# Leaving out the constant products between TensorE's real work where no next batch's front runs

## The chip, the cores and the metric

The kernel runs on 1 core of one Trainium2 chip. The metric is the device time of one launch in microseconds (us), lower is better. The median of the runs before is 1230.06 us, from 1229.4 to 1231.27 in 3 runs.

## The reference, cut to what matters

The input x is 8 batches of 750 tokens by 128 features, all float32. Three layers follow one another:

```python
# tokenizer: 5 neighbouring tokens side by side, a product with W, relu, batch norm over all batches
xc = concatenate([x[:, i:i + 746, :] for i in range(5)], axis=-1)
h = relu(einsum('btf,of->bto', xc, W) + b)
h = gamma * (h - mean(h)) * rsqrt(var(h) + EPS) + beta          # 8 x 746 x 128
# attention with one head on the normalised h
h = h + softmax(q @ k.T) @ layernorm(h)
# top-16 attention with 8 heads of 16 on the normalised h
y = layernorm(h); y = y + conv3(y) + pos_b
q, k, v = split(y @ qkv_w.T + qkv_b)                            # per head 746 x 16
logits = einsum('bmd,bpd->bmp', q * scale, k)                   # per head 746 x 746
idx = top_k(logits, 16); attn = softmax(the 16 logits); out = attn @ the 16 rows of v
h = h + out @ wo_w.T + wo_b
```

Each batch has 8 heads and 6 tiles of 128 queries, so 48 tiles of 128 x 746 logits in which the sixteen largest of each row must be found: 384 such tiles in all.

## The kernel before, in words

**The stream of tiles.** After the tokenizer and the first batch's own front, the kernel goes through the 384 tiles in periods of two tiles. `calendar` (L75) lists the periods as (b, j, front): b is the batch, j = 0, 2, 4, ... the step in it (running on to 72, that is into the next batch's tiles, so that (6, 52) is at tiles 4 and 5 of batch 7), and front is the batch whose front part (layer norm, one-head attention, conv, q, k and v) is worked in beside it. There is no such batch (front is None) from (6, 40) on: that is from 8 tiles before the end of batch 6, through all of batch 7, to the end.

**What one tile costs each engine.** TensorE makes the logits of a tile (`scores`, L989: two products of 373 columns, into the bank pair[0] or pair[1]). VectorE finds the eight largest (`top_a`, MAX8, L1467), takes them out (`rest`, MATCH_REPLACE8, L1473) and finds the next eight (`top_b`, MAX8, L1480). ScalarE makes from the 16th largest value and the logits a penalty (`pen`, L1285), which also frees the bank for the scores of the tile two later. Once per period TensorE transposes a correction (`rows`, L1021), which ScalarE puts into the operand `stack` (L1330). Two tiles behind, TensorE makes the logits again, transposed and with the penalty added (`masked`, L1007: twelve pairs of products of 128 columns per two tiles), ScalarE takes their exponential (`wT`, L1276), and in every second period TensorE multiplies the weights of four tiles with v (`products`, L1030: 48 records in the trace, `pair<-wT,v_aug`), whose result ScalarE copies out (`o_heads`, L1318).

**Order of the work.** Each engine follows an order that is written out by hand; the engines meet at semaphores. TensorE's order in a period (L1041) is: scores of the first tile, masked of the first, a job F (a transposition or product of a front or of a head's output), **warm**, scores of the second tile, masked of the second, products in every second period, **warm**, rows, **warm**, and three more job places. The jobs' names and places are planned ahead (`PLACES`, `END`, `AFTER`, `LAST_END`): `v1` is half of the v product, `o_rows` and `o_cols` transpose head outputs, `out` is the last projection.

**Constant products.** `warm` (L880) makes products of two weight tiles, `wo_cols` by `W_cols`, into a bank that nobody reads from at the time. Their values are used by nothing. Each is one float32 product, two records in the trace (`pair<-W_cols,wo_cols`). How many come at each of the three places in a period is looked up in a table by j: the WARM tables with a front, the ALONE tables without one, the TAIL tables at the end of the last batch (j from 46 on). Before them TensorE waits until ScalarE has copied the last job F out:

```python
if j >= TPB - 2 and b == B - 1:
    count = tail.get(j, 0)
else:
    count = (alone if front is None else with_front).get(j % TPB, 0)
if count:
    pe.wait_ge(s_drain, last_f[-1] + 1)
for _ in range(count):
    mm(pair[3][:, 0, 0:P], wo_cols[:], W_cols[:, 0, :])
```

**The end.** After the last tile's penalty the work goes one step after another: masked, exponential, products (j = 50), o_heads, `o_rows3` (j = 52), a copy, two VectorE instructions (`last_heads`, L1505 and L1508), `o_cols0` and `o_cols1` (j = 54), a copy, `out0` and `out1` (j = 56), the residual on VectorE (L1517) and the store.

Of the kernel before, what the change touches and what calls it, by code (L numbers as in the profile page):

```python
# [45 lines left out]
WARM_MID = {4: 2, 8: 1, 12: 2, 16: 2, 20: 2, 24: 2, 28: 2, 42: 2}  # L46
WARM_ROWS = {0: 5, 4: 6, 8: 1, 32: 5, 36: 3, 40: 5, 44: 5}
WARM_END = {4: 1, 8: 1, 12: 1, 16: 1, 20: 1, 24: 1, 26: 1, 42: 2}
ALONE_MID = {4: 2, 6: 2, 8: 2, 10: 2, 12: 2, 14: 2, 16: 2, 18: 2, 20: 2, 22: 2, 24: 2, 26: 2, 28: 2, 30: 2, 32: 2, 34: 2, 36: 2, 38: 2, 40: 2, 42: 2}
FILL_ROWS, FILL_ENTRY = 12, 26  # L50
TAIL_MID, TAIL_ROWS, TAIL_END = {48: 4}, {}, {46: 3, 48: 4, 50: 2, 52: 2}
ALONE_ROWS = {4: 3, 8: 3, 12: 3, 16: 3, 20: 3, 24: 3, 28: 3, 32: 3, 36: 3, 40: 3, 44: 3}
ALONE_END = {2: 2, 4: 3, 8: 3, 10: 2, 12: 3, 14: 2, 16: 3, 18: 2, 20: 3, 22: 2, 24: 3, 28: 3, 32: 2, 34: 2, 36: 2, 38: 2, 40: 3}

NEEDS = {"q0": "xn_cols0", "q1": "xn_cols1", "k0": "xn_cols0", "k1": "xn_cols1", "S0.0": "k0", "S1.0": "k1",
         "S0.2": "q1", "conv0": "y_cols0", "conv1": "y_cols0", "conv2": "y_cols1",
# [64 lines left out]
def audio_tower_kernel(nc: bass.Bass, x, tok_W, tok_b, tok_gamma, tok_beta, attn_Wq, attn_bq, attn_Wk, attn_bk,  # L121
# [32 lines left out]
    with ExitStack() as ctx:  # L154
# [581 lines left out]
        def _(pe):  # L736
# [143 lines left out]
            def warm(b, j, front, with_front, alone, tail):  # L880

                if b < 0 or (b, j) == (0, 0):
                    return
# [8 lines that stand above are left out]
# [129 lines left out]
            def rows(n):  # L1021

                if n:
                    pe.wait_ge(s_wT, 2 * n)
                pe.wait_ge(s_shift, n // 2 + 1)
                for s in range(2):
                    last = mm(pair[2][0:RQ + 2, s, 3 * P:4 * P], shift[:, s, :], ident_bf[:])
                last.then_inc(s_row, 1)

            def products(g, number):  # L1030
                pe.wait_ge(s_wT, 2 * (GROUP * number + GROUP))
                if number:
                    pe.wait_ge(s_o, number)
                for k in range(NT):
                    for m in range(GROUP):
                        h = (GROUP * g + m) // NT % HEADS
                        last = mm(pair[3][LANE * m:LANE * (m + 1), 1, 3 * P:4 * P], v_aug[:, k, DA * h:DA * h + LANE],
                                  wT[:, g % 2, k, m, :], k == 0, k == NT - 1)
                last.then_inc(s_pv, 1)

            def period(b, j, front, before):  # L1041
# [14 lines left out]
                if not late:  # L1056
                    job(b, j, "F", front)
                warm(b, j, front, WARM_MID, ALONE_MID, TAIL_MID)
                if i is not None and n:
# [6 lines left out]
                if g is not None:  # L1066
# [5 lines left out]
                    products(g, number)  # L1072
                warm(b, j, front, WARM_ROWS, ALONE_ROWS, TAIL_ROWS)
                if i is not None:
                    rows(n)
                warm(b, j, front, WARM_END, ALONE_END, TAIL_END)
                job(b, j, "G", front)
# [531 lines left out]
```

## Time and profile before

| | |
|---|---|
| runs, median (lowest to highest) | 1230.06 us (1229.4 to 1231.27) |
| profiled execution, device time | 1230.96 us |
| its span, first to last instruction | 1229.2 us |
| TensorE (PE) busy | 1143.8 us, 93% |
| VectorE (DVE) busy | 1130.3 us, 92% |
| ScalarE (ACT) busy | 978.4 us, 80% |
| mean granted clock of TensorE | 0.994 |

Busy shares are means over stages with different limits, and a busy PE counts a matmul from its start to its modelled end, so it is not a PE at its peak. The granted clock is a share of 2.4 GHz: 1.00 is 2.4 GHz, 0.50 is 1.2 GHz. DVE is busy in nine tenths or more of nearly every slice after the start.

### The profile page before, as it was taken

The page shows a single profiled execution, that of the slowest core. Times are in us where ns is not written, and L with a number is a line of the kernel's source. Part 1 is how long each engine was busy: PE and PEld are TensorE (multiplying, and loading weights), DVE is VectorE, ACT ScalarE, POOL GpSimd, SP SyncE. Part 2 cuts the span into 40 slices and gives each one's busy share as a digit, 9 for nine tenths or more (in the row PEclk, how much of TensorE's full clock was granted, in tenths as well). Part 3 has the DMA queues.
Part 4 walks back from the last instruction along what each step waited for, and adds up shares of the span by engine and source line. Part 5 has one row for each costly group of instructions (what it writes and reads, how often), then busy time and mean ns, then how long its engine had stood idle before and what let it go on. Part 6 is the DMA issues. An engine that isn't in the chain of part 4 may idle for free. (4 is left out here: it accounts for less than half of the span.)

```text
span 1229.2 us, 35913 instructions
## 1 busy us (share of the span) xinstructions
PE 1143.8 (93%) x13493; PEld 858.8 (70%) x13493; DVE 1130.3 (92%) x1957; ACT 978.4 (80%) x2027; POOL 333.1 (27%) x739
## 2 busy tenths in 40 slices
PE   7898999899999999999999999999999999889897
PEld 4576767677777767776777767776777767666666
DVE  2446999999999999999999999999999999999995
ACT  2354888888888888888888888888888888766775
POOL 2114122511244122521244122521254122311001
PEclk9999999999999999999999999999999999989999
DMA  3001000100001000110011000110011000110000
GB/s 100 29 1 58 17 16 21 59 20 13 21 34 58 18 16 22 60 33 12 21 39 54 18 16 21 60 33 15 19 40 53 18 15 21 59 32 17 17 21 27
DMA packets 36977, 37.61 MB, mean 31 GB/s; under 512 B 5254, under 2 KB 36678, under 8 KB 36806
## 3 DMA queue, kind: packets, MB, share of 16 engines
q1 hardware_dynamic: 36678, 35.21, 8.6%
q8 instruction: 109, 1.79, 0.5%
q14 instruction: 62, 0.51, 0.1%
q10 hardware_dynamic: 128, 0.10, 0.0%
HBM read 22.51 MB, written 12.49 MB: 28 GB/s over the span
## 5 line engine op out<-in xcount | busy, mean ns | idle before, releaser
L738 PE MATMUL pair<-stack 98*128 98x128 bf16 (+1 forms) x3072 | 465.7, 247 | 36.0 <-ACT pen L1285 33.2
L1285 ACT ACTIVATE pen<-pair,top_b 128x746 bf16<-128x746 f32 x384 | 339.3, 884 | 123.5 <-DVE top_b L1480 118.7
L738 PEld LDWEIGHTS pair<-stack 98*128 98x128 bf16 (+1 forms) x3072 | 269.9, 98 | 233.3 <-ACT pen L1285 100.5
L1276 ACT ACTIVATE wT<-pair 128x384 f32<-128x384 f32 x768 | 334.9, 494 | 37.3 <-PE pair L738 36.3
L1480 DVE MAX8 top_b<-rest 128x8 f32<-128x746 f32 x384 | 355.5, 926 | 7.7
L1467 DVE MAX8 top_a<-pair 128x8 f32<-128x746 f32 x384 | 356.3, 928 | 5.3 <-PE pair L738 5.0
L1473 DVE MATCH_REPLACE8 rest<-top_a,pair 128x746 f32<-128x746 f32 x384 | 354.6, 923 | 0.6 <-issue 0.6
L738 PE MATMUL pair<-neg_big,pen 128*128 128x128 bf16 x2304 | 309.7, 220 | 0.0
L738 PEld LDWEIGHTS pair<-neg_big,pen 128*128 128x128 bf16 x2304 | 225.9, 98 | 1.9
L709 POOL CAST shift<-top_a 128x2 bf16<-128x2 f32 x192 | 37.0, 193 | 624.2 <-DVE top_a L1467 495.8
L738 PE MATMUL pair<-W_cols,wo_cols 128*128 128x128 f32 x1084 | 170.5, 288 | 4.8 <-ACT kT L1231 2.7
L738 PE MATMUL pair<-wT,v_aug 128*32 128x128 f32 x4608 | 147.7, 277 | 0.0
L738 PEld LDWEIGHTS pair<-W_cols,wo_cols 128*128 128x128 f32 x1084 | 139.5, 193 | 10.1 <-ACT kT L1231 3.8
L738 PEld LDWEIGHTS pair<-wT,v_aug 128*32 128x32 f32 x4608 | 121.5, 111 | 10.8 <-issue 0.4
L738 PE MATMUL pair<-kT,qT 128*128 128x373 f32 x192 | 80.8, 508 | 0.0
L738 PE MATMUL pair<-ident_bf,shift 128*98 128x128 bf16 x384 | 57.2, 231 | 23.7 <-POOL shift L711 18.6
L1330 ACT ACTIVATE stack<-pair 2x256 bf16<-2x256 f32 x192 | 72.2, 376 | 7.0 <-PE pair L738 2.2
L738 PE MATMUL pair<-xn,probT 128*128 128x128 f32 x576 | 74.5, 279 | 0.7 <-ACT probT L1164 0.6
L738 PEld LDWEIGHTS pair<-ident_bf,shift 128*98 128x98 bf16 x384 | 32.3, 122 | 57.2 <-issue 28.2
L738 PEld LDWEIGHTS pair<-xn,probT 128*128 128x128 f32 x576 | 68.4, 192 | 2.2 <-ACT probT L1164 1.2
L711 POOL TENSOR_TENSOR shift<-top_a,shift 128x2 bf16<-128x2 f32 x192 | 39.0, 203 | 15.6 <-POOL shift L709 0.2
L1235 ACT ACTIVATE att_sc<-pair 128x373 f32<-128x373 f32 x84 | 41.8, 498 | 1.0
(168 smaller groups left out, 1175.5 us busy)
## 6 DMA issues: line engine op xcount, KB each, us to landing
qk_parts<-parts SPq DMA_DIRECT2D x48, 192.0 KB, 2.0
stack<-qk_parts SPq DMA_DIRECT2D x126, 72.0 KB
stack<-qk_parts SPq DMA_DIRECT2D x126, 48.0 KB
stack<-qk_parts SPq DMA_DIRECT2D x126, 24.0 KB
x_sb<-in_x_dram SPq DMA_DIRECT2D x16, 187.5 KB
out_dram<-res SPq DMA_DIRECT2D x7, 320.0 KB
out_dram<-res SPq DMA_DIRECT2D x8, 53.0 KB
W_rows<-in_L_tok_W_dram SPq DMA_DIRECT2D x1, 320.0 KB, 2.9
```

The lines of the kernel that those rows point to most:

```text
L709: apart(nc.gpsimd.tensor_copy(shift[:, :, RQ:RQ + 1], top_a[:, :, 0:1])).then_inc(s_shift1, 1)
L711: nc.gpsimd.tensor_tensor(shift[:, :, RQ + 1:RQ + 2], top_a[:, :, 0:1], shift[:, :, RQ:RQ + 1], ALU.subtract).then_inc(s_shift, 1)
L738: return nc.tensor.matmul(o, lhsT=l, rhs=r, start=start, stop=stop, skip_group_check=True)
L1235: ins = nc.scalar.activation(att_sc[:, (H2 + 1) * half:(H2 + 1) * half + H2], product, ACT.Copy)
L1276: nc.scalar.activation(wT[:, (i // GROUP) % 2, 3 * f:3 * f + 3, i % GROUP, :], pair[2][:, f, 0:3 * P].rearrange("p (k q) -> p k q", q=P), ...
L1285: nc.scalar.activation(halves(pen[:, s, 0:N]), pair[s][:, :, 0:H2], ACT.Relu, bias=top_b[:, s, 7:8], scale=-1.0).then_inc(s_pen, 1)
L1330: nc.scalar.activation(stack[RQ:RQ + 2, (i // NT) % 2, 0, P * (i % NT):P * (i % NT + 2)].rearrange("p (s q) -> p s q", s=2), pair[2][RQ:RQ ...
L1467: apart(nc.vector.max(top_a[:, s, :], pair[s][:, :, 0:H2])).then_inc(s_ta, 1)
L1473: apart(nc.vector.match_replace(halves(rest[:, s, :]), top_a[:, s, :], pair[s][:, :, 0:H2], -3.0e38)).then_inc(s_rest, 1)
L1480: apart(nc.vector.max(top_b[:, s, :], rest[:, s, :])).then_inc(s_tb, 1)
```

## The change

The tables for periods without a front are emptied. The tables with a front (WARM) stay as they are, and so do the constants in the first batch's front (FILL). Where a count is zero, `warm` neither makes products nor waits.

```diff
-ALONE_MID = {4: 2, 6: 2, 8: 2, 10: 2, 12: 2, 14: 2, 16: 2, 18: 2, 20: 2, 22: 2, 24: 2, 26: 2, 28: 2, 30: 2, 32: 2, 34: 2, 36: 2, 38: 2, 40: 2, 42: 2}
+ALONE_MID = {}
 FILL_ROWS, FILL_ENTRY = 12, 26
-TAIL_MID, TAIL_ROWS, TAIL_END = {48: 4}, {}, {46: 3, 48: 4, 50: 2, 52: 2}
-ALONE_ROWS = {4: 3, 8: 3, 12: 3, 16: 3, 20: 3, 24: 3, 28: 3, 32: 3, 36: 3, 40: 3, 44: 3}
-ALONE_END = {2: 2, 4: 3, 8: 3, 10: 2, 12: 3, 14: 2, 16: 3, 18: 2, 20: 3, 22: 2, 24: 3, 28: 3, 32: 2, 34: 2, 36: 2, 38: 2, 40: 3}
+TAIL_MID, TAIL_ROWS, TAIL_END = {}, {}, {}
+ALONE_ROWS = {}
+ALONE_END = {}
```

The tables hold no entry for j % 48 = 44 to 48 but the one of ALONE_ROWS at 44, so that the periods (6, 46) and (6, 48) have no constant products before the change either, and (6, 50) has two.

## Rows read from the trace of the kernel before

**Rows 1.** The page: busy time by engine, and granted clock in 40 slices.

```profile
PE 1143.8 (93%) x13493; PEld 858.8 (70%) x13493; DVE 1130.3 (92%) x1957; ACT 978.4 (80%) x2027; POOL 333.1 (27%) x739
...
PEclk9999999999999999999999999999999999989999
```

**Rows 2.** DVE by line, 1094 to 1205 us: count, busy us, mean ns, idle before.

```profile
L1480 DVE MAX8 top_b<-rest 128x8 f32<-128x746 f32 x40 | 37.2, 929 | 1.8
L1467 DVE MAX8 top_a<-pair 128x8 f32<-128x746 f32 x40 | 37.1, 928 | 0.0
```

**Rows 3.** Busy time by stage, constant products alone (tile W_cols): length, PE busy (records), PEld.

```profile
1057.00:1094.00 37.00, 5.91 (x34) 4.79 (x34) 0.00 (x0) 0.00 (x0) 0.91 0.16 55
1094.00:1205.00 111.00, 33.81 (x216) 27.67 (x216) 0.00 (x0) 0.00 (x0) 1.00 0.05 18
1205.00:1229.00 24.00, 5.46 (x36) 4.48 (x36) 0.00 (x0) 0.00 (x0) 1.00 0.12 34
```

**Rows 4.** Busy time by stage: length, PE, PEld, DVE, ACT, POOL, clock, DMA, GB/s.

```profile
1094.00:1205.00 111.00, 99.86 (x1321) 76.19 (x1319) 107.53 (x161) 79.05 (x157) 9.36 (x41) 1.00 0.05 18
...
1081.00:1084.00 3.00, 1.32 (x16) 0.88 (x14) 3.00 (x5) 2.06 (x6) 0.40 (x2) 1.00 0.03 11
...
1087.00:1090.00 3.00, 3.00 (x48) 2.67 (x50) 2.91 (x6) 1.62 (x3) 0.40 (x2) 0.50 0.42 129
```

**Rows 5.** Timeline, period (6, 40): start us, length us, instruction, [idle before <- releaser].

```profile
1056.03 0.88 ACT L1285 ACTIVATE pen<-pair,top_b 128x746 bf16<-128x746 f32 x1
...
1058.27 0.71 PE L738 MATMUL pair<-W_cols,wo_cols 128*128 128x128 f32 x4 [1.24 <-ACT v_rows L1258]
...
1059.39 0.94 DVE L1467 MAX8 top_a<-pair 128x8 f32<-128x746 f32 x1 [1.47 <-PE pair L738]
```

**Rows 6.** Timeline, periods (6, 48) to (6, 52): a lull, and products at low clock.

```profile
1083.26 0.28 PE L738 MATMUL pair<-ident_bf,shift 128*98 128x128 bf16 x2 [1.23 <-POOL shift L711]
...
1086.26 0.91 PE L738 MATMUL pair<-stack 96*128 96x373 bf16 x3 [0.66 <-ACT pen L1285]
...
1088.28 2.79 PE L738 MATMUL pair<-wT,v_aug 128*32 128x128 f32 x48
...
1090.99 0.45 PE L738 MATMUL pair<-ident_bf,shift 128*98 128x128 bf16 x2
...
1091.24 1.17 PE L738 MATMUL pair<-W_cols,wo_cols 128*128 128x128 f32 x4
...
1092.20 0.64 PE L738 MATMUL pair<-stack 96*128 96x373 bf16 x3
1092.87 0.94 DVE L1467 MAX8 top_a<-pair 128x8 f32<-128x746 f32 x1 [2.01 <-PE pair L738]
```

**Rows 7.** Timeline near 250 us, the other such group: products partly at low clock.

```profile
247.79 2.22 PE L738 MATMUL pair<-wT,v_aug 128*32 128x128 f32 x48
...
249.95 0.31 PE L738 MATMUL pair<-ident_bf,shift 128*98 128x128 bf16 x2
...
251.06 0.54 PE L738 MATMUL pair<-stack 96*128 96x373 bf16 x3
...
251.64 0.94 DVE L1467 MAX8 top_a<-pair 128x8 f32<-128x746 f32 x1 [1.25 <-PE pair L738]
```

**Rows 8.** Timeline, period (6, 54): the same work at full clock.

```profile
1100.75 1.52 PE L738 MATMUL pair<-wT,v_aug 128*32 128x128 f32 x48
...
1103.11 0.63 PE L738 MATMUL pair<-stack 96*128 96x373 bf16 x3 [0.26 <-ACT pen L1285]
```

**Rows 9.** Timeline, the end: last head's outputs, their transposition, the projection.

```profile
1221.61 0.36 DVE L1508 TENSOR_TENSOR o_n<-o_raw,o_inv 128x192 f32<-128x192 f32 x1
...
1222.12 0.84 PE L813 MATMUL pair<-ident,o_n 128*128 128x128 f32 x6
...
1223.21 1.61 PE L738 MATMUL pair<-wo_cols,oT 128*128 128x128 f32 x12 [0.25 <-ACT oT L1266]
```

## The prediction

> **What bounds the kernel now.** I read the page first: TensorE and VectorE are both busy for nine tenths of the span, and the granted clock is full in all slices but one, near the end [rows 1]. So the stage decides, and I went to the stretch that the change touches. Grouped by line, from 1094 to 1205 us, VectorE does 40 tiles, and its first MAX8 of a tile never waited for TensorE: the idle ahead of it is 0.0 us, ahead of the last MAX8 1.8 us over 40 [rows 2]. In that stage VectorE is the bound: 107.53 of 111 us busy [rows 4]. TensorE has 99.86 us, of which 33.81 are constant products [rows 3]; without them 66.05 us would be left. So in this stage the constant products occupy an engine that is not the bound. What they can do is hold TensorE's clock, or stand in front of real work; both are to be priced.
>
> The table by stage shows what TensorE's clock does without them, because one place has almost none already: the periods (6, 46) and (6, 48). There TensorE is busy 1.32 of 3 us at 2.4 GHz (clock 1.00), and a few us later the clock is 0.50, 1.2 GHz [rows 4]. VectorE's only two waits for TensorE ahead of a MAX8 between 1057 and 1205 us are one behind a constant product and one in this dip of the clock [rows 5, 6].
>
> **What is removed.** 34 + 216 + 36 = 286 records [rows 3], two each, so 143 products, 45.2 us of TensorE's busy time. Nothing is added and nothing else changes place; the waits that stood before the products go with them. Under a VectorE that never waits, their time alone is worth nothing. The sum has four terms.
>
> *Term 1, the stall in period (6, 40): -1.47 us.* Here TensorE stood 1.24 us for ScalarE to copy v1 out, only because the constant products ask for it, and then made them (four records, 0.71 us); VectorE waited 1.47 us for the scores behind them [rows 5]. The scores themselves need the penalty, which ended at 1056.03 + 0.88 = 1056.91, and VectorE could have begun at 1059.39 - 1.47 = 1057.92. Scores take 0.63 us [rows 8], so from 1056.91 they are in time with 0.4 us to spare. The whole wait goes; at worst (something else on ScalarE is late next) nothing of it does.
>
> *Term 2, the stall that the present dip costs: -2.01 us* [rows 6]. It leaves the sum here and comes back, without its constants, in term 3.
>
> *Term 3, dips of the clock, one for each group of products: +8.4 us.* The lull before the dip is nothing special to its place: in every second period TensorE has rows and nothing else between one masked tile and the next scores, with an idle of 1.23 us ahead of the rows [rows 6]. Products come once in two periods, so about every 11.1 us (1100.75 and 1088.28 are one such step, with a stall of about 1.3 in it) [rows 6, 8]. From 1088 us to the last tile that makes 12 groups. The change makes each of these cycles like the one that fell. What a dip costs is read at the two groups that fell into one. Products take 1.52 us at full clock [rows 8], 2.79 at 1.2 GHz [rows 6], 2.22 where the clock came back in the middle [rows 7]. VectorE then waited 2.01 and 1.25 us. But in both, other work of TensorE stood between the rows and the next scores, which an unfilled cycle doesn't have: in the first, rows ended at 1090.99 + 0.45 = 1091.44 and scores began at 1092.20, so 0.76 us are the constants' own; in the second, 249.95 + 0.31 = 250.26 to 251.06, 0.80 us of a front's work. That leaves 1.25 and 0.45 us. The first may rise again, since its scores came as the clock came back (0.64 us) and would begin while it is low (0.91) [rows 6]: 1.25 + 0.27 = 1.52. A cycle in which the clock comes back before the products, or doesn't fall, costs nothing: at full clock scores still waited 0.26 us for the penalty, not for TensorE [rows 8]. Nor does a low clock alone in scores cost much: those of 0.91 us were followed by no wait of VectorE. The ends for a group are so 0 and 1.52 us. The two measured cases, stripped, have a mean of (0.45 + 1.52)/2 = 0.99; with a case of zero as a third the mean is 0.66. I take 0.7: 12 x 0.7 = 8.4.
>
> *Term 4, the end: +1.8 us.* From the last penalty on, TensorE's work is in series with everything. At full clock the constants there are nearly hidden: the last ones end when o_n is already done (1221.97) and delay the transposition to 1222.12, 0.15 us [rows 9]; with the pair before the same, the gain is at most 0.3. If the clock falls in the last 10 us, each piece is longer: products by 2.79 - 1.52 = 1.27; the projection's twelve float32 records (1.61 us [rows 9]) by three times what four such records lost, 1.17 - 0.71 [rows 5, 6], so 1.4; the two transpositions and the last masked tile, by the ratio of the same two rows, some 0.35, 0.35 and 0.5 (estimates). In all 3.9. The ends are -0.3 and +3.9; the middle is 1.8, since the gaps of ScalarE's and VectorE's steps stand between TensorE's pieces there, and nothing then keeps it busy throughout.
>
> *Sum:* -1.47 - 2.01 + 8.4 + 1.8 = +6.7 us on the profiled execution's 1230.96, or 1237.7. That execution is 0.9 above the median of the runs, so the forecast for a median is 1230.06 + 6.7 = **1237 us**, slower by 0.5%. Its own range has the ends of each group, 0.45 and 1.52, twelve times (5.4 and 18.2), and those of term 4: 1231 to 1249.
>
> **A rule against the row.** The Trainium skill, page "TensorE: Matmul & The Clock Gate", section "Why this matters for your kernels", asks only that long idle gaps between bursts of matmuls be avoided. By it the lulls here, broken by the rows, would leave the clock alone, and the time would be that of the first rival. The same page's "A second HAM failure mode: psum-queue depth-cycling" says that short idles between groups of matmuls, if they come often, make the clock swing between its two levels. The trace has one case of it, at 1087 us with a granted clock of 0.50 [rows 4], and agrees with the second.
>
> **Rivals.**
> - *The clock holds, and the kernel is faster.* TensorE's real work, 66 of 111 us, suffices, and the dip at 1086 us was a chance of its place. Then terms 1 and 2 stand, with the 0.3 of the end: 1230.06 - 3.8 = 1226. For it: the kernel had only two dips after its start that reached a group of products. Against it: the one lull of this kind without constants did fall. It decides from the point at which fewer than about five groups in twelve are hit. Chance 0.12.
> - *Gain and loss cancel.* Half the groups escape, at 0.3 us on average 3.6 us, and the end is neutral: 1230. Chance 0.08.
> - *The clock stays at 1.2 GHz nearly throughout.* Then each group costs 1.52, and the four scores of two periods are each late by 0.27 more: 2.6 x 12 = 31, the end +3.9, terms 1 and 2 -3.5: 1261. For it: with no constants nothing is put in to bring the clock back. Against it: at 1.2 GHz TensorE's own work is dense (3.00 of 3 us busy [rows 4]), and the clock did come back after the products. Chance 0.08.
>
> **How the numbers follow.** The forecast has 0.72. About 0.2%, 2.5 us, is what a measurement of this kernel can tell from no change. Slower by more than that: 0.70 of the forecast's 0.72, the third rival's 0.08 and a little of the second, 0.79. Faster: the first rival and a little of the second, 0.13. Within: 0.08. The range that should hold 8 in 10 runs from 1229, which takes in the cancelling case, to 1250, the forecast's upper end; the first and last rivals stay outside.
>
> **What would show it.** In the changed profile: (1) no wait of VectorE near 1058 us, and everything after it 1.5 us earlier up to the first dip; (2) granted clock in the slices from 1075 us on at mixed values, with 0.50 in several stretches about 11 us apart; (3) waits of VectorE's top_a for TensorE (scores) after groups of products, 12 at most, none much over 1.5 us, 8 us in sum; (4) products with durations between 1.52 and 2.8 us; (5) in the end, products or the projection's records longer than now. If the clock reads 1.00 throughout, terms 3 and 4 are wrong, and the kernel is faster. If waits come without a low clock, the reason is another than mine.

## The result and the profile after

The changed kernel takes 1239.92 us in the median (1238.94 to 1242.69 in 4 runs), the kernel before, in four runs beside it, 1230.23: a ratio of 1.0082, 95% interval 1.0069 to 1.0095. It is slower by 9.7 us. The profiled execution is the slowest of its four, 1242.69 us with a span of 1241.0; what is split up below is this span against 1229.2.

The page of the changed kernel, busy time by engine and granted clock in 40 slices (to be set beside [rows 1]):

```profile
PE 1133.9 (91%) x13207; PEld 846.1 (68%) x13207; DVE 1131.6 (91%) x1957; ACT 979.3 (79%) x2027; POOL 333.8 (27%) x739
...
PEclk9999999999999999999999999999999999877777
```

TensorE has 286 records fewer (13493 - 13207) and 10 us less busy time instead of the 45 that went: what is left runs longer. The clock is below full in the last six slices, where one was before.

VectorE by line, from 1094 to 1205 us (count, busy us, mean ns, idle before, who ended it), which answers to [rows 2]:

```profile
L1480 DVE MAX8 top_b<-rest 128x8 f32<-128x746 f32 x38 | 35.3, 929 | 1.7
...
L1467 DVE MAX8 top_a<-pair 128x8 f32<-128x746 f32 x37 | 34.6, 935 | 5.8 <-PE pair L738 5.8
```

In the same 111 us VectorE now gets through 37 or 38 tiles instead of 40, and the first MAX8, which never waited, waits 5.8 us for TensorE's scores. Over the whole stretch, VectorE's waits (us in total, times, longest):

```profile
DVE top_a L1467 <- PE pair L738: 10.5, 10, 1.7
DVE o_inv L1505 <- ACT o_raw L1262: 8.0, 1, 8.0
```

Ten waits for scores with 10.5 us stand in the place of two with 1.47 and 2.01 [rows 5, 6]. The first dip comes at once. By stage (length, PE, PEld, DVE, ACT, POOL, clock, DMA, GB/s), the changed kernel's first 12 us without constants, and the stretch of [rows 4]:

```profile
1057.00:1060.00 3.00, 1.82 (x20) 1.19 (x18) 2.91 (x5) 2.62 (x7) 2.53 (x5) 1.00 0.37 131
1060.00:1063.00 3.00, 1.58 (x16) 1.02 (x16) 2.82 (x6) 2.16 (x4) 2.15 (x2) 0.85 0.39 137
1063.00:1066.00 3.00, 2.96 (x34) 2.34 (x38) 3.00 (x6) 1.58 (x5) 0.40 (x2) 0.50 0.19 66
1066.00:1069.00 3.00, 3.00 (x43) 2.31 (x36) 1.56 (x2) 1.28 (x4) 0.00 (x0) 0.51 0.19 54
1094.00:1205.00 111.00, 84.69 (x1006) 60.33 (x1006) 101.99 (x152) 73.95 (x147) 8.97 (x39) 0.78 0.06 17
```

TensorE is busy 1.82 and 1.58 of 3 us, its clock falls to 1.2 GHz (0.50), TensorE becomes full (2.96 and 3.00 of 3), and VectorE loses its time in the last of these stages (1.56 of 3). In 1094 to 1205 us the mean granted clock is 0.78. The timeline of the first period without constants shows what goes and what follows:

```profile
1057.49 0.69 PE L738 MATMUL pair<-stack 96*128 96x373 bf16 x3
...
1058.37 0.93 DVE L1467 MAX8 top_a<-pair 128x8 f32<-128x746 f32 x1
...
1060.04 0.28 PE L738 MATMUL pair<-ident_bf,shift 128*98 128x128 bf16 x2 [1.22 <-POOL shift L711]
```

Scores come at 1057.49, behind the v1 product and no longer behind its copy, and the MAX8 has no wait (1.47 before [rows 5]). Then the lull, 1.22 us of idle ahead of rows, is as empty as that of [rows 6]. One of the costliest dips, timeline of the changed kernel near 1210 us, which answers to [rows 6]:

```profile
1206.40 0.91 PE L738 MATMUL pair<-stack 96*128 96x373 bf16 x3 [0.54 <-ACT pen L1285]
...
1208.42 2.79 PE L738 MATMUL pair<-wT,v_aug 128*32 128x128 f32 x48
...
1211.13 0.45 PE L738 MATMUL pair<-ident_bf,shift 128*98 128x128 bf16 x2
1211.38 0.85 PE L813 MATMUL pair<-ident,o_heads 128*128 128x128 f32 x3
...
1212.02 0.68 PE L738 MATMUL pair<-stack 96*128 96x373 bf16 x3
...
1212.74 0.94 DVE L1467 MAX8 top_a<-pair 128x8 f32<-128x746 f32 x1 [1.73 <-PE pair L738]
```

The whole row of products runs at 1.2 GHz (2.79 us), a transposition stands behind rows too, and VectorE waits 1.73 us. Wait and slow products go together one to one: of the fourteen groups of products from 1065 us up to the end, ten took 1.99 to 2.79 us, and the ten waits stand behind these; four took 1.52 us as at full clock, and there is no wait behind them.

A dip that costs nothing, by stage:

```profile
1108.00:1111.00 3.00, 1.66 (x14) 1.26 (x15) 2.91 (x5) 1.65 (x3) 1.77 (x3) 0.82 0.01 5
1111.00:1114.00 3.00, 2.93 (x39) 2.12 (x41) 2.91 (x5) 1.79 (x5) 0.40 (x2) 0.61 0.04 8
1114.00:1117.00 3.00, 2.44 (x54) 1.71 (x44) 2.91 (x5) 2.41 (x6) 0.00 (x0) 1.00 0.00 0
```

Here the clock came back before the products, and VectorE is busy 2.91 of 3 us in all three. The end, from the chain that ended last (start, length, what), answers to [rows 9]:

```profile
1227.39 2.83 PE pair L738 x48
...
1230.67 0.88 PE pair L813 x3
...
1232.72 1.51 PE pair L813 x6
1234.23 2.51 PE pair L738 x12
```

Products took 1.52 us before [rows 8], the second transposition (x6) 0.84, the projection (x12) 1.61 [rows 9]; the mean granted clock from 1226 to 1237 us is 0.54, so nearly all of it ran at 1.2 GHz.

Of the span's +11.7 us, +0.5 was there before the first period without constants (the MAX8 at 1055.91 stands at 1056.44). VectorE's waits for scores give -3.5 + 10.5 = +7.0, and the end, from the start of the last second MAX8 to the end of the span, 17.9 instead of 15.0, gives +2.9. Some 1.3 are left, and by as much VectorE's busy time grew (1130.3 to 1131.6). Part of it goes with the waits as well: VectorE starts an instruction about 0.09 us before the one ahead has ended, when it needn't wait (second MAX8 at 1203.08, 0.94 long, next MAX8 at 1203.93, kernel before), and each wait loses that: eight waits more than before, 0.7 us. The other 0.6 are in the main longer instructions of VectorE, such as a first MAX8 of 935 ns instead of 928 in the mean; why they are longer stays open.

### The profile page after: what moved, and what is told of

Its sections match the earlier page's. It is cut to its first block and busy times, and to the rows that moved or that the text cites. A ratio compares the mean times of both kernels' runs of the same rounds, so it can differ in the third digit from the quotient of the medians.

```text
span 1241.0 us, 35341 instructions
## 1 busy us (share of the span) xinstructions
PE 1133.9 (91%) x13207; PEld 846.1 (68%) x13207; DVE 1131.6 (91%) x1957; ACT 979.3 (79%) x2027; POOL 333.8 (27%) x739
## 5 line engine op out<-in xcount | busy, mean ns | idle before, releaser
L738 PE MATMUL pair<-stack 98*128 98x128 bf16 (+1 forms) x3072 | 479.0, 252 | 45.9 <-ACT pen L1285 41.0
L738 PEld LDWEIGHTS pair<-stack 98*128 98x128 bf16 (+1 forms) x3072 | 276.2, 99 | 242.6 <-ACT pen L1285 102.4
L738 PE MATMUL pair<-neg_big,pen 128*128 128x128 bf16 x2304 | 319.9, 224 | 0.0
L738 PEld LDWEIGHTS pair<-neg_big,pen 128*128 128x128 bf16 x2304 | 231.1, 100 | 2.7
L738 PE MATMUL pair<-wT,v_aug 128*32 128x128 f32 x4608 | 157.9, 289 | 1.0 <-ACT wT L1276 1.0
L738 PEld LDWEIGHTS pair<-wT,v_aug 128*32 128x32 f32 x4608 | 129.3, 116 | 14.0 <-issue 2.2
L738 PE MATMUL pair<-W_cols,wo_cols 128*128 128x128 f32 x798 | 125.4, 288 | 3.2 <-ACT kT L1231 2.7
L738 PEld LDWEIGHTS pair<-W_cols,wo_cols 128*128 128x128 f32 x798 | 102.6, 193 | 7.5 <-ACT kT L1231 3.8
```

The source lines that it names most:

```text
L738: return nc.tensor.matmul(o, lhsT=l, rhs=r, start=start, stop=stop, skip_group_check=True)
```

## Experiments

Theory A is the prediction's: the clock falls in the lull of each two periods, and the products behind it come late. Rival B: the clock only stands by; the loss is in the end, or in the changed order of TensorE's work. Run by run:

**The loop's constants out, the end's kept.** The changed kernel with one line of before:

```diff
-TAIL_MID, TAIL_ROWS, TAIL_END = {}, {}, {}
+TAIL_MID, TAIL_ROWS, TAIL_END = {48: 4}, {}, {46: 3, 48: 4, 50: 2, 52: 2}
```

> The ALONE tables are emptied, the TAIL tables stay: the loop without constants, the end with them. Theory A (the loss is the clock's: it falls in each lull, and the products after it come late): the loop's waits of VectorE for scores stay at about 10 us in some 10 to 13 places, and the end runs at 2.4 GHz again, 15.0 us from the start of the last second MAX8 to the end of the span as before, not 17.9. So 2 to 3 us less than with the whole change: about 1237 us. Rival B (the loss is in the serial end alone, the loop's new waits only replace those that go): about 1230 us.

Measured: 1239.15 us, ratio 1.0068 (1.0052 to 1.0083). VectorE's waits:

```profile
DVE top_a L1467 <- PE pair L738: 11.5, 11, 1.9
DVE o_inv L1505 <- ACT o_raw L1262: 6.2, 1, 6.2
DVE res L1517 <- PE pair L738: 2.3, 1, 2.3
```

The loop's waits are there without the end's change, and the end is as before, 15.0 us. That the end alone makes the loss, one half of B, falls. A's number missed: the median is 0.8 us below the whole change's, not 2 to 3. In the profiled executions the end is 2.9 us shorter, but 1.3 more were lost ahead of it (eleven waits, 11.5 us), and each kernel's own runs spread over 3.7 us. So the median doesn't show the end's part here.

**The end's constants out, the loop's kept.**

```diff
-TAIL_MID, TAIL_ROWS, TAIL_END = {48: 4}, {}, {46: 3, 48: 4, 50: 2, 52: 2}
+TAIL_MID, TAIL_ROWS, TAIL_END = {}, {}, {}
```

> The TAIL tables are emptied, the ALONE tables stay: the loop with its constants, the end without. Theory A: the clock falls in the last 15 us and the end takes 17 to 18 us instead of 15.0; VectorE's waits in the loop are the two of the kernel before (1.47 and 2.01 us). About 1233 us (1231 to 1234). Rival B (the loss is the end's alone): about 1239 us. A third view, that the loop's low clock is what makes the end slow (its last dip runs into it): no change, 1230 us.

Measured: 1233.03 us, ratio 1.0022 (1.0012 to 1.0031). VectorE's waits, and the end by stage:

```profile
DVE o_inv L1505 <- ACT o_raw L1262: 7.5, 1, 7.5
DVE res L1517 <- PE pair L738: 3.7, 2, 3.0
DVE top_a L1467 <- PE pair L738: 2.8, 2, 1.5
```

```profile
1215.00:1232.00 17.00, 7.94 (x81) 6.43 (x81) 1.70 (x4) 3.59 (x10) 0.25 (x1) 0.76 0.16 46
```

The loop has its two waits (2.8 us), the end's clock is 0.76 in the mean, and the end takes 17.4 us instead of 15.0: 2.4 us, with the loop ahead of it at full clock but for the one dip of the kernel before. The median is 2.9 us above that of the kernel before (1230.18 beside it). So the end's clock falls by itself, and the third view falls.

**Term 1 alone.**

```diff
-                warm(b, j, front, WARM_MID, ALONE_MID, TAIL_MID)
+                warm(b, j, front, WARM_MID, {} if (b, j) == (B - 2, 40) else ALONE_MID, TAIL_MID)
```

> The kernel before, but in period (6, 40) the two constant products between the two tiles and the wait for v1's copy ahead of them are left out; all others stay. Term 1 of the prediction by itself: VectorE's wait of 1.47 us near 1059 us goes and the time is 1.5 us shorter, 1228.7 us. If the clock falls as soon as one place is left without constants, a dip near 1065 us costs 1.3 to 1.7 us and the time is 1230 us as before.

Measured: 1229.04 us, ratio 0.9991 (0.9982 to 1.0000). One wait of VectorE is left, that of the dip near 1091 us:

```profile
DVE top_a L1467 <- PE pair L738: 1.9, 1, 1.9
```

The wait at v1 is gone, with no new dip; the median moved 1.1 of the 1.5 us, which by itself is at the edge of what this measurement tells.

**Term 1 and the lull filled.** As the last, and in the two periods that had none:

```diff
-ALONE_ROWS = {4: 3, ...
+ALONE_ROWS = {0: 3, 4: 3, ...
-ALONE_END = {2: 2, ...
+ALONE_END = {0: 3, 46: 2, 2: 2, ...
```

> As the run without the wait at v1, and constants are added where the kernel before has none, around rows in the periods (6, 46) and (6, 48): three ahead of and three behind rows in (6, 48), two behind rows in (6, 46). Theory A: the clock stays at 2.4 GHz from 250 us to the end, neither of VectorE's two waits is left, and the time is 1.47 + 2.01 = 3.5 us shorter than before: 1226.7 us. Rival (the clock is a bystander; the wait of 2.01 us comes from the constants behind the products): the wait stays or grows, 1229 us or more.

Measured: 1227.26 us, ratio 0.9977 (0.9968 to 0.9987): faster than the kernel before. VectorE's first MAX8 and the clock by stage:

```profile
L1467 DVE MAX8 top_a<-pair 128x8 f32<-128x746 f32 x58 | 53.9, 929 | 0.0
```

```profile
1057.00:1094.00 37.00, 32.27 (x417) 24.27 (x416) 35.84 (x55) 27.50 (x56) 10.83 (x21) 1.00 0.17 55
1094.00:1205.00 111.00, 100.24 (x1321) 76.20 (x1321) 107.53 (x162) 79.64 (x158) 9.37 (x41) 1.00 0.06 18
```

Eight constant products more, in the lull, and the 2.01 us are gone, with the clock at 1.00 in both stages. B's other half falls: constants behind the products are still there, the wait is not. The median moved 2.9 of the 3.5 us that were expected.

**Three in the lull, none elsewhere; and the same three elsewhere.** From the loop without constants (end as before):

```diff
-ALONE_ROWS = {}
+ALONE_ROWS = {j: 3 for j in range(0, 48, 4)}     # in the lull
+ALONE_ROWS = {j: 3 for j in range(2, 48, 4)}     # behind the products, the other run
```

> The loop without any constants but three ahead of rows in every second period, the one without products (j = 0, 4, 8, ...), where TensorE idles 1.2 us for the rows' input; the end as before. Theory A (the clock falls in this lull alone): the clock stays at 2.4 GHz from about 250 us to the end, no wait of VectorE for scores is left in the loop, 1226.5 to 1227.5 us: as fast as the run with all constants and the lull filled, with a third of them. Rival (what counts is how many constants there are over the whole loop): dips remain, 1232 to 1238 us.

> As the run with three in the lull, but the three stand ahead of rows in the other period, behind the products (j = 2, 6, 10, ...): the same number, another place. Theory A: the lull is as empty as without any, so the clock falls in nearly each of the 13 cycles, and the three (0.66 us at full clock, 1.0 at low) now stand between the products and the next scores: 10 waits that are each some 0.6 us longer, 1240 to 1247 us, slower than the loop without any (1239). Rival (the number counts): as the run with three in the lull.

Measured: in the lull 1230.84 us (1229.69 to 1234.91), ratio 1.0010 (1.0000 to 1.0020); elsewhere 1250.74 us, ratio 1.0162 (1.0145 to 1.0179). Waits and the stage from 1094 to 1205 us, in the lull:

```profile
DVE top_a L1467 <- PE pair L738: 3.0, 4, 1.7
```

```profile
1094.00:1205.00 111.00, 84.80 (x1139) 61.60 (x1140) 104.72 (x156) 76.60 (x151) 8.97 (x39) 0.92 0.06 18
```

And elsewhere, the waits, the same stage, and one group of the timeline:

```profile
DVE top_a L1467 <- PE pair L738: 22.7, 12, 2.7
```

```profile
1094.00:1205.00 111.00, 86.36 (x960) 63.32 (x961) 93.35 (x139) 67.65 (x135) 8.24 (x35) 0.78 0.06 17
```

```profile
1206.32 2.79 PE L738 MATMUL pair<-wT,v_aug 128*32 128x128 f32 x48
...
1209.04 1.62 PE L738 MATMUL pair<-W_cols,wo_cols 128*128 128x128 f32 x6
1210.49 0.29 PE L738 MATMUL pair<-ident_bf,shift 128*98 128x128 bf16 x2
1210.62 0.86 PE L738 MATMUL pair<-stack 96*128 96x373 bf16 x3
...
1211.19 0.94 DVE L1467 MAX8 top_a<-pair 128x8 f32<-128x746 f32 x1 [2.27 <-PE pair L738]
```

The same number of constants per cycle is worth -8 us in one place and +12 in the other, set against none (1239.15). The place decides; the rival, that the number does, falls. But A's number missed on both sides. Three in the lull lower the dips from about twelve to five and don't end them. Elsewhere they cost more than expected: 1.62 us at low clock between products and scores, and 12 waits with a mean of 1.9 us. The clock of that stage is as low as in the changed kernel (0.78), so what the +12 measures is constants in the way of late scores, on top of dips that they did not prevent.

**Late at full clock.** The kernel with the lull filled, and six constants between products and rows:

```diff
+ALONE_ROWS |= {j: 6 for j in range(2, 48, 4)}
```

> The run with the lull filled (clock at 2.4 GHz), and six more constants, 1.33 us, between products and rows in the periods with products: they make TensorE as late there as a low clock makes it (2.79 - 1.52 = 1.27 us), without a low clock. Theory A (a dip costs because scores come late behind the products): VectorE waits some 0.7 to 1.1 us for scores at each of the 13 places, 9 to 14 us in sum, 1236 to 1241 us, with the granted clock at 1.00. Rival (a low clock costs in other ways, and this lateness is hidden): under 1230 us.

Measured: 1238.12 us, ratio 1.0064 (1.0047 to 1.0081). Waits and clock:

```profile
DVE top_a L1468 <- PE pair L739: 9.1, 13, 0.8
```

```profile
1094.00:1205.00 111.00, 101.10 (x1324) 84.34 (x1323) 101.43 (x151) 74.26 (x146) 9.04 (x39) 1.00 0.06 18
```

With the clock at 1.00 the same lateness of TensorE makes VectorE wait at all 13 places, 0.70 us each, and the kernel is nearly as slow as the loop without constants (1239.15). So late scores make VectorE wait with no low clock at all. The 0.70 us is about half of what a whole row of products at 1.2 GHz costs (1.29 to 1.73 us in the changed kernel): there rows (0.45 us instead of 0.28) and, in part, scores are slow as well. That nothing but lateness is in a dip's cost is likely, not shown. This run also bears out the 0.09 us: its span is 10.9 us above that of the kernel with the lull filled, 0.5 of it from before the first changed period; of the 10.4 left, 9.1 us of waits and 13 times 0.09 make 10.3.

**Six in the lull, none elsewhere.**

```diff
-ALONE_ROWS = {}
-ALONE_END = {}
+ALONE_ROWS = {j: 3 for j in range(0, 48, 4)}
+ALONE_END = {j: 3 for j in range(0, 48, 4)}
```

> The run with three in the lull fell into five dips. Here three more stand behind rows in the same period, so that both idle stretches of the lull are filled and nothing else has constants (loop: six in two periods; the end as before). Theory A, mended (what decides is the whole stretch from the last products to the next ones, and three left enough of it empty for a fall now and then): no dip from 250 us to the end, no wait of VectorE in the loop, 1227 us, as with all constants and the lull filled. Rival (the constants in the other places are needed too): again some dips and 1229 to 1232 us.

Measured: 1228.71 us, ratio 0.9986 (0.9977 to 0.9995), between the two expectations. Two dips are left, as the rival said, with two waits:

```profile
DVE top_a L1467 <- PE pair L738: 0.6, 2, 0.3
```

These waits are of another kind. Every row of products ran at full clock (1.52 us). The clock had fallen earlier, ahead of the constants in the lull; six records of them then took 1.59 us instead of 0.89, and the scores behind were late (0.32 and 0.33 us). With constants everywhere there were no such dips, so those in the other places seem to have some use, though little.

**The end trimmed.** The kernel with the lull filled, without the last two pairs:

```diff
-TAIL_MID, TAIL_ROWS, TAIL_END = {48: 4}, {}, {46: 3, 48: 4, 50: 2, 52: 2}
+TAIL_MID, TAIL_ROWS, TAIL_END = {48: 4}, {}, {46: 3, 48: 4}
```

> The run with all constants and the lull filled, without the last two pairs of constants at the end (j = 50 and 52), which stand 0.15 us each in the serial chain. If the clock holds over the last 6 us without them: 14.7 us instead of 15.0 from the start of the last second MAX8 to the end of the span, and 0.3 us off the time. If it falls there: up to 2 us more.

Measured: 1227.77 us, ratio 0.9980 (0.9971 to 0.9989), no better than with them. The end takes 15.0 us as before. The timeline:

```profile
1218.52 0.36 DVE L1508 TENSOR_TENSOR o_n<-o_raw,o_inv 128x192 f32<-128x192 f32 x1
...
1219.03 0.84 PE L813 MATMUL pair<-ident,o_n 128*128 128x128 f32 x6 [1.18 <-DVE o_n L1508]
```

The transposition starts 0.15 us after o_n's end (1218.88) with nothing ahead of it on TensorE. The 0.15 us that I had read as the constants' delay [rows 9] is the handover. The clock held over these last 6 us without them.

## Why the prediction was right

The sign, the mechanism and the range were right: 1239.92 lies in 1229 to 1250, 2.9 us above the 1237 forecast.

- *What bounds the stage:* right. VectorE's waits for scores account for most of the difference, and removing 45 us of TensorE's work gained nothing but term 1.
- *Term 1, -1.47 us:* right: the wait is gone in the changed kernel and in the run of term 1 alone, where the median moved 1.1 us.
- *Term 2, -2.01 us:* right as a place: that wait left, and a dip's wait came at the same group (1.29 us, where the prediction had 1.25, or 1.52 with slow scores). The lull filled shows the 2.01 to be the dip's.
- *Term 3, +8.4 us:* the right mechanism, undersized. I had 12 groups at 0.7, from 1088 us on; there are 14, since the lulls of (6, 40) and (6, 44) are emptied too, and the first dip falls on the group at 1065 us. Ten of them made VectorE wait, 10.5 us, 0.75 per group, and each wait costs 0.09 more than its idle. So some 11.4 in that execution, the slowest of four; the median one was 2.8 us faster and has no profile. The bounds 0 and 1.52 were passed where a transposition also stood behind rows (1.60, and twice 1.73).
- *Term 4, +1.8 us:* 2.9 in the changed kernel, 2.4 by itself, between the bounds. The clock was low for most of the end (0.54 from 1226 to 1237 us), so the middle was too low. The end's gain of 0.3 doesn't exist.
- *The rivals:* in 1094 to 1205 us the clock neither held nor stayed low (0.78). The first rival's gain, 1226, is what the kernel with the lull filled comes to (1227.26), by adding constants instead of taking them out. Nor did gain and loss cancel: +9.7 us.

The Trainium skill, page "TensorE: Matmul & The Clock Gate", section "A second HAM failure mode: psum-queue depth-cycling", has the clock swing between its levels on frequent short idles: the changed kernel's clock agrees with it, 0.50 and 1.00 in turn with an idle of 1.22 us ahead of the first fall.

*Open:* which stretch exactly decides on a fall. Three and six constants in the lull left five and two dips, constants everywhere and in the empty lull none in the loop; the runs don't say why those few. Nor is the end's part seen when the medians of the whole change and of the loop alone are compared; the run without the end's constants shows it.

## What to carry to other kernels

An engine that is not the bound can still need filler work, if its clock depends on it and a chain with little slack hangs on it (here some 0.6 us: 1.33 us of lateness cost 0.70); price the filler by the stretch in which there is none, not by its busy time. Place counted more than number here: put it where the engine idles for another engine, and not between a long row of products and what the bound waits for (three there cost 12 us on top of the dips, six cost 11 us at full clock). And look at what the filler itself waits for: a wait ahead of work that nobody needs can stop the bound.

## What the runs showed that was not expected

The dip near 250 us [rows 7] is not in every execution. By stage, 243 to 253 us, the kernel before and then the run of term 1 alone, which has the same instructions there:

```profile
243.00:253.00 10.00, 8.89 (x106) 6.53 (x105) 8.48 (x16) 7.21 (x14) 4.02 (x8) 0.83 0.01 2
```

```profile
243.00:253.00 10.00, 8.23 (x113) 5.79 (x112) 9.72 (x18) 7.61 (x15) 4.42 (x10) 1.00 0.01 2
```

The same code had a clock of 0.83 in one execution and 1.00 in the other, and VectorE was busy 1.2 us more in the second, which is its wait of 1.25 us [rows 7]. So a dip at the margin comes and goes between executions. All eleven profiled kernels have the same instructions up to there, and four of the eleven executions had the dip. These four began VectorE's first tile 112.70 to 113.39 us after the start of the span, the seven without it 113.48 to 114.23. So a few tenths of a microsecond in the moment at which the same work comes may decide on this dip; eleven executions don't prove it. That such dips make the spread of about 2 us in the kernel before (1229.4 to 1231.27) and of 5 us in the one with three in the lull is likely, but not shown.
